# The last batch of an attention block: statistics by batch-statistics instructions from PSUM, output scaled by two engines, batch 14's copies on VectorE

## The chip, the cores and the metric

One Trainium2 chip, one core. The time is the device time of one execution in microseconds; lower is better. A core has TensorE (PE in the profile; its weight loads are PEld), VectorE (DVE), ScalarE (ACT), GpSimd (POOL) and SyncE (SP), which here issues all transfers between the core's memory (SBUF) and HBM. Each engine runs its own list of instructions in the order written; between engines, semaphores order the work. PE writes PSUM, which DVE and ACT can read and POOL cannot.

## What is computed

x has 16 batches of 512 rows and 128 columns. The layer is attention with 16 heads of 8 columns and rotary positions, then a matrix of signs, each with a layer norm after the residual:

```python
def _layernorm(x, axis=-1, eps=1e-05):
    m = jnp.mean(x, axis=axis, keepdims=True)
    v = jnp.var(x, axis=axis, keepdims=True)
    return (x - m) / jnp.sqrt(v + eps)
...
    x = _layernorm(x + _L0_attn_ref(x, L0_attn_wq, L0_attn_wk, L0_attn_wv, L0_attn_wo), axis=-1)
    x = _layernorm(x + _L0_ffn_ref(x, L0_ffn_weight), axis=-1)   # x @ sign(weight).T
```

The attention is softmax(q k^T / sqrt(8)) v per head, with a final projection wo.

## The kernel before

Work is counted in steps, numbered by `at`. A stage is one batch and one group of four heads; it has 8 steps, so the 16 batches have 64 stages and 512 steps. A step has two heads at one tile of 128 keys. Four steps are a block, and PE and ACT walk block by block (the chain of `if` tests at the top of each block puts in the rarer work of that block).

For each step PE computes scores twice: once in `r_ps` (a ring of four PSUM banks), from which DVE takes the row maxima (line 781), and, 16 steps later, shifted by the maxima in `t_ps` (three banks), from which ACT takes the exponential (line 683). PE then multiplies the probabilities with the values into `o_ps` (line 518). So the maxima end 16 steps before the exponentials: from step 496 on DVE has no maxima left, while ACT has exponentials until step 511.

The rest of a batch follows some 50 steps behind its start. For batch b: DVE inverts the denominators, POOL multiplies (`att_n`), PE projects (`mixed_heads`, line 546, in the ring), ACT copies the result to `mixed` (line 712), POOL adds x (`x_mixed`, line 943), PE multiplies half by half with `w_x` (`layer_out`, line 573, two halves in two ring banks), ACT copies each half to `z` (line 718), POOL squares it (line 950), DVE sums the squares (line 806), and POOL makes the rstd and `y` (lines 912 to 921). `w_x` holds two matrices side by side, so that each row comes out as two vectors of 128: z0 = the centred result of both layers before the second norm, and z1 = the centred row after the first sum. With s0 and s1 their mean squares, the two norms together are z0 / sqrt(s0 + EPS*s1 + EPS*EPS). For batch 14 these steps fall at: `mixed` at step 500, `z` at steps 508 and 512.

Batch 15, the last, has nothing behind it to hide in and takes a shorter path without HBM. At step 504 PE makes the denominators of its first two head groups (line 551) and DVE inverts them (line 794). After the last values PE makes, from `o_sum`, the denominators of the other two (line 658), tile by tile of 128 rows, DVE inverts them (line 812), and DVE (tile 0) or POOL (tiles 1 to 3) multiplies (lines 815 and 960). PE sums x and the heads for tile t in ring bank t: `last_x` (line 554) and `last_heads` (line 562); `last_z_full` counts the tiles. ACT copies the tile (256 columns: z0 and z1) to `last_z` (line 743). DVE squares it (line 821) and sums the squares (line 824). After two tiles DVE makes s0 + EPS*s1 + EPS*EPS (lines 826 to 830), and POOL raises it to the power -1/2 (line 965, `last_rstd`). When the sums of all four tiles are made, DVE scales z0 into `y` (line 836), and SP stores two tiles at a time (line 459). POOL's `normalise(14)` stands in its list ahead of its multiplications of batch 15.

Of the kernel before, what the change touches and what calls it, by code (L numbers as in the profile page):

```python
# [163 lines left out]
def body(nc, x_t, wq_t, wk_t, wv_t, wo_rows, wo_last, den_rows, wf, rope_tab, ident_in, y_out):  # L164
# [8 lines left out]
    with ExitStack() as ctx:  # L173
# [65 lines left out]
        den_sel = sb("den_sel", [P, P])  # L239
        last_rcp = sb("last_rcp", [P, 2, SEQ])  # L240
        last_att = sb("last_att", [P, 2, SEQ])
        last_z = sb("last_z", [P, TILES, 2, D])
        last_sq = sb("last_sq", [P, TILES, 2, D])
        last_sums = sb("last_sums", [P, TILES, 2])
        last_var = sb("last_var", [P, 3, TILES])
        last_rstd = sb("last_rstd", [P, TILES])

        t_ps = ps("t_ps", [P, T_BANKS, SEQ])
# [58 lines left out]
        last_att_ready = sem("last_att_ready")  # L307
        last_tile_ready = sem("last_tile_ready")
        last_z_full = sem("last_z_full")
        last_z_read = sem("last_z_read")  # L310
        last_sq_ready = sem("last_sq_ready")
        last_sums_ready = sem("last_sums_ready")
        last_var_ready = sem("last_var_ready")
        last_rstd_ready = sem("last_rstd_ready")
        last_y_ready = sem("last_y_ready")

        FIRST_STEPS, ROPE_STEPS, MSPLIT_STEPS, NORM_STEPS = 7, 7, 4, 5
        SETUP_CONST, SETUP_ALL = 1, 8
# [21 lines left out]
        def _(sp):  # L340
# [114 lines left out]

            for half in range(2):
                ts = slice(2 * half, 2 * half + 2)
                sp.wait_ge(last_y_ready, 2 * half + 2)
                sp.dma_start(y_out[BATCH - 1].rearrange("(t p) d -> p t d", p=P)[:, ts, :], y[:, 1, ts, :]) \
                    .then_inc(y_out_done[1], 16)  # L460
            sp.wait_ge(y_out_done[0], BATCH // 2 * 16)
# [209 lines left out]
        @block.scalar  # L671
        def _(act):
            qk_banks, value_banks, mixed_banks, out_banks = \
                ring_banks("qk"), ring_banks("value"), ring_banks("mixed"), ring_banks("out")
            maxima_banks, shifted_banks = t_banks("maxima"), t_banks("shifted")

            def exp(step, h):
                m, k = stage_of(step)
                c, u = divmod(k, PAIRS)
                act.wait_ge(t_full, 2 * step + 2 - h)  # L680
                if k % PAIRS == 0 and m:
                    act.wait_ge(pv_done, (m - 1) * TILES + c + 1)
                act.activation(probs[:, c, u, h, :], t_ps[:, next(shifted_banks), :], ACT.Exp, scale=SCALE).then_inc(p_ready, 1)  # L683

            act.wait_ge(first_v_full, 1)
            act.copy(v_nat[:, 0, :, :], o_ps[:, :].rearrange("p (t d) -> p t d", d=D)).then_inc(v_read, 1)

            for at in range(FIRST, LAST, BLOCK):
                if (m := maxima_at(at)) is not None:
                    act.wait_ge(maxima_full, m + 1)  # L690
                    if m >= 2:
                        act.wait_ge(mrow_done[m % 2], (m // 2) * 32)
                    act.copy(max_t[:, m % 2, :], t_ps[0:6 * MAXIMA, next(maxima_banks), 0:P // 2].bitcast(bf16)) \
                        .then_inc(maxima_read, 1)
                for side, b in enumerate((query_at(at), key_at(at))):
                    if b is not None:
                        act.wait_ge(qk_full, (b - 1) * 2 + side + 1)
                        if b > 2:
                            act.wait_ge(rope, rope_count(b - 2, 1, 2))
                            act.wait_ge(swap_done[b % 2], ((b - 1) // 2) * 32)  # L700
                        act.copy(qk_raw[:, b % 2, side, :], r_ps[:, next(qk_banks), :]).then_inc(qk_read, 1)  # L701
                if (b := value_at(at)) is not None:
                    act.wait_ge(v_full, b)
                    if b >= 3:
                        act.wait_ge(v_staged, (b - 2) * GROUPS)
                    act.copy(v_nat[:, b % 3, :, :], r_ps[:, next(value_banks), :].rearrange("p (t d) -> p t d", d=D)) \
                        .then_inc(v_read, 1)
                if (b := mixed_at(at)) is not None:
                    act.wait_ge(mixed_full, b + 1)
                    if b:  # L710
                        act.wait_ge(x_mixed_ready, b)
                    act.copy(mixed[:, :], r_ps[:, next(mixed_banks), :]).then_inc(mixed_read, 1)  # L712
                for half in range(2):
                    if (b := out_at(at, half)) is not None:
                        act.wait_ge(z_full, 2 * b + half + 1)
                        if b:
                            act.wait_ge(norm, b * NORM_STEPS)
                        act.copy(z[:, 2 * half:2 * half + 2, :, :],  # L718
                                 r_ps[:, next(out_banks), :].rearrange("p (t a d) -> p t a d", a=2, d=D)).then_inc(z_read, 1)
                for step in range(at, at + BLOCK - 1):  # L720
                    if shifted_step(step) is not None:
                        exp(step, 1)
                        exp(step, 0)
                if (m := stage_at(at, 2, 0)) is not None and m % 2 == 0:
                    j = m // 2
                    act.wait_ge(pv_done, (m + 2) * TILES)
                    if j >= 2:
                        act.wait_ge(o_out_done[j % 2], j // 2 * 16)
                    act.copy(o_sum[:, j % 2, :], o_ps[:, :]).then_inc(o_read, 1)
                if shifted_step(at + BLOCK - 1) is not None:  # L730
                    exp(at + BLOCK - 1, 1)
                    exp(at + BLOCK - 1, 0)
                for n, dst in ((0, wf_cen[:, :]), (1, w_x[:, 0, :])):
                    if at == -12 + 4 * n:
                        act.wait_ge(w_full, n + 1)
                        act.copy(dst, o_ps[:, 0:D]).then_inc(w_read, 1)
                if at == -4:
                    act.wait_ge(w_full, 3)
                    act.copy(w_last[:, :, :].rearrange("p q n -> p (q n)"), o_ps[:, :]).then_inc(w_read, 1)

            for t in range(TILES):
                act.wait_ge(last_z_full, t + 1)
                act.copy(last_z[:, t, :, :], r_ps[:, t, 0:2 * D].rearrange("p (a d) -> p a d", d=D)).then_inc(last_z_read, 1)

        @block.vector
        def _(dve):
            score_banks = ring_banks("score")

            def first_batch(side, step, half):
                c = slice(half * SEQ // 2, (half + 1) * SEQ // 2)  # L750
# [38 lines left out]
            for at in range(FIRST, LAST):  # L789
                if (step := score_step(at)) is not None:  # L790
                    score_maxima(step)
                if first_dens_at(at):
                    dve.wait_ge(last_dens_full, 1)
                    dve.reciprocal(last_rcp[:, 0, :], r_ps[:, dens_bank, :]).then_inc(last_rcp_ready, 1)
# [22 lines left out]
            for half in range(2):  # L817
                ts = slice(2 * half, 2 * half + 2)
                for t in (2 * half, 2 * half + 1):
                    dve.wait_ge(last_z_read, t + 1)  # L820
                    dve.tensor_tensor(last_sq[:, t, :, :], last_z[:, t, :, :], last_z[:, t, :, :], ALU.mult) \
                        .then_inc(last_sq_ready, 1)
                    dve.wait_ge(last_sq_ready, t + 1)
                    dve.tensor_reduce(last_sums[:, t, :], last_sq[:, t, :, :], AX.X, ALU.add).then_inc(last_sums_ready, 1)
                dve.wait_ge(last_sums_ready, 2 * half + 2)
                dve.tensor_scalar(last_var[:, 0, ts], last_sums[:, ts, 1], EPS / D, EPS * EPS, ALU.mult, ALU.add) \
                    .then_inc(last_var_ready, 1)
                dve.tensor_scalar(last_var[:, 1, ts], last_sums[:, ts, 0], 1.0 / D, None, ALU.mult).then_inc(last_var_ready, 1)
                dve.wait_ge(last_var_ready, 3 * half + 2)
                dve.tensor_tensor(last_var[:, 2, ts], last_var[:, 0, ts], last_var[:, 1, ts], ALU.add) \  # L830
                    .then_inc(last_var_ready, 1)
            dve.wait_ge(y_out_done[1], (BATCH // 2 - 1) * 16)
            for half in range(2):
                dve.wait_ge(last_rstd_ready, half + 1)
                for t in (2 * half, 2 * half + 1):
                    dve.tensor_scalar(y[:, 1, t, :], last_z[:, t, 0, :], last_rstd[:, t:t + 1], None, ALU.mult) \
                        .then_inc(last_y_ready, 1)

        @block.gpsimd
        def _(pool):  # L840
# [120 lines left out]
                                   last_rcp[:, 1, P * t:P * t + P], ALU.mult).then_inc(last_att_ready, 1)  # L961
            for half in range(2):
                ts = slice(2 * half, 2 * half + 2)
                pool.wait_ge(last_var_ready, 3 * half + 3)
                pool.tensor_tensor(last_rstd[:, ts], last_var[:, 2, ts], minus_half[:, ts], ALU.pow) \
                    .then_inc(last_rstd_ready, 1)

# [33 lines left out]
```

## Time and profile before

| | |
|---|---|
| median of 3 executions | 719.79 us (718.35 to 720.86) |
| the profiled execution | 718.37 us |
| its span in the trace | 716.6 us |
| busy share of the span: PE, DVE, ACT, POOL | 95%, 92%, 85%, 56% |

The page describes one execution. The span runs from the first to the last event that the trace has; the profiled execution's own time is 1.8 us longer. Busy shares are means over the whole span. In a timeline each row is a start and a duration in us, an engine, a line of the kernel, an operation with output and input, a count (x6: six merged), and in brackets the idle time before it with what ended it. PE counts a matmul in fp32 as several instructions.

### The profile page before, as it was taken

To read this page: it belongs to the slowest core of one execution; us is meant where nothing else is said; L and a number is where in the kernel's file an instruction comes from. 1 tells how busy PE (TensorE), PEld (TensorE's weight loads), DVE (VectorE), ACT (ScalarE), POOL (GpSimd) and SP (SyncE) were. 2 spreads that over 40 slices of the span, in tenths; PEclk is the share of its full clock that TensorE was granted. 3 is DMA by queue.
4 is the path that set the end of the run, shared out by engine and by line. 5 is a ranking of instruction groups with operands and counts; after the bars stand their busy time and mean duration, and the time that the engine had idled before them with its cause. 6 is when DMAs were issued, how large, how long until landed. Compare 5 with 4: busy or idle time off the path is not lost.

```text
span 716.6 us, 14388 instructions
## 1 busy us (share of the span) xinstructions
PE 680.5 (95%) x4552; PEld 197.4 (28%) x4552; DVE 662.5 (92%) x1121; ACT 606.5 (85%) x1219; POOL 402.2 (56%) x688
## 2 busy tenths in 40 slices
PE   4799999999999999999999999999999999999996
PEld 1222222222222222222222222222223222222223
DVE  4599999999999999999999999999999999999935
ACT  1049899999998999998999999999999999989893
POOL 4175447384656747465674847567583856632323
PEclk9579999999999999999999999999999999999999
DMA  4615442535444352543445264444526344432101
GB/s 148 175 48 154 127 130 74 171 95 165 119 145 123 109 170 77 177 125 129 125 125 164 64 177 124 130 134 147 140 64 188 103 151 117 146 95 61 53 13 30
DMA packets 73397, 86.22 MB, mean 120 GB/s; under 512 B 15302, under 2 KB 49094, under 8 KB 73322
## 3 DMA queue, kind: packets, MB, share of 16 engines
q1 hardware_dynamic: 73322, 85.30, 40.3%
q8 instruction: 37, 0.61, 0.4%
q14 instruction: 38, 0.31, 0.2%
HBM read 38.83 MB, written 37.72 MB: 107 GB/s over the span
## 4 chain that ended last, share of the span: by engine, by line
PE 70%; DVE 20%; ACT 5%; issue 3%; DMA 1%; SPq 0%; POOL 0%; POOLq 0%; DVEq 0%; ACTq 0%
PE o_ps L518 27%; DVE neg_max L781 16%; PE r_ps L502 15%; PE t_ps L493 15%; ACT probs L683 5%; PE r_ps L573 4%; PE r_ps L533 2%; PE r_ps L546 2%; DVE sums L806 2%; PE t_ps L540 1%; PE r_ps L528 1%; DVE last_rcp L812 0%; DMA qk_scr<-parts 0%; DMA wq<-wq_t 0%; DMA qk_slot<-qk_scr 0%
## 5 line engine op out<-in xcount | busy, mean ns | idle before, releaser
L781 DVE TENSOR_REDUCE neg_max<-r_ps 128x1 f32<-128x512 f32 x1024 | 620.5, 678 | 26.7 <-PE r_ps L502 22.3
L683 ACT ACTIVATE probs<-t_ps 128x512 f32<-128x512 f32 x1024 | 539.9, 604 | 43.7 <-PE t_ps L493 34.4
L493 PE MATMUL t_ps<-qk_slot 51*128 51x512 bf16 x1024 | 301.6, 383 | 11.5 <-ACT probs L683 9.1
L502 PE MATMUL r_ps<-qk_slot 48*128 48x512 bf16 x1024 | 298.4, 388 | 12.4 <-DMA qk_slot<-qk_scr 8.1
L518 PE MATMUL o_ps<-probs,v_slot 128*32 128x512 f32 x2048 | 272.5, 604 | 0.0
L493 PEld LDWEIGHTS t_ps<-qk_slot 51*128 51x128 bf16 x1024 | 71.3, 93 | 205.7 <-ACT probs L683 193.5
L502 PEld LDWEIGHTS r_ps<-qk_slot 48*128 48x128 bf16 x1024 | 73.2, 94 | 168.0 <-issue 72.7
L872 POOL TENSOR_TENSOR rope_b<-qk_swap,cos_sin 128x512 f32<-128x512 f32 x30 | 38.2, 1274 | 64.4 <-DMA qk_swap<-qk_raw 64.4
L518 PEld LDWEIGHTS o_ps<-probs,v_slot 128*32 128x32 f32 x2048 | 40.4, 108 | 80.6 <-issue 78.7
L891 POOL CAST max_parts<-neg_max 128x16 bf16<-128x16 f32 x64 | 12.7, 198 | 73.8 <-DVE neg_max L781 73.6
L912 POOL TENSOR_SCALAR var<-sums 128x4 f32<-128x4 f32 x15 | 2.9, 193 | 79.0 <-DVE sums L806 79.0
L869 POOL TENSOR_TENSOR rope_a<-qk_raw,cos_sin 128x512 f32<-128x512 f32 x30 | 38.8, 1294 | 2.0 <-ACT qk_raw L701 2.0
L874 POOL TENSOR_TENSOR rope_r<-rope_a,rope_b 128x512 f32<-128x512 f32 x30 | 38.3, 1276 | 0.1
L950 POOL TENSOR_TENSOR sq<-z 128x512 f32<-128x512 f32 x30 | 31.2, 1039 | 9.4 <-ACT z L718 8.9
L943 POOL TENSOR_TENSOR x_mixed<-mixed,x_all 128x512 f32<-128x512 f32 x15 | 19.2, 1280 | 30.7 <-ACT mixed L712 30.7
L879 POOL TENSOR_TENSOR rope_rest<-rope_r,parts 128x512 f32<-128x512 f32 x30 | 34.8, 1159 | 2.4
L883 POOL TENSOR_TENSOR parts<-rope_rest,parts 128x512 bf16<-128x512 f32 x30 | 34.8, 1160 | 0.3
L701 ACT COPY qk_raw<-r_ps 128x512 f32<-128x512 f32 x30 | 17.6, 585 | 19.7 <-PE r_ps L528 19.1
L573 PE MATMUL r_ps<-w_x,x_mixed 128*128 128x256 f32 x120 | 33.9, 405 | 0.0
L806 DVE TENSOR_REDUCE sums<-sq 128x4 f32<-128x512 f32 x30 | 20.3, 675 | 7.4 <-POOL sq L950 7.4
L938 POOL TENSOR_TENSOR att_n<-att 128x512 f32<-128x512 f32 x15 | 19.1, 1272 | 10.7 <-DMA att<-rcp_scr 10.7
L573 PEld LDWEIGHTS r_ps<-w_x,x_mixed 128*128 128x128 f32 x120 | 20.3, 189 | 8.9 <-issue 6.4
(92 smaller groups left out, 399.6 us busy)
## 6 DMA issues: line engine op xcount, KB each, us to landing
qk_slot<-qk_scr SPq DMA_DIRECT2D x256, 96.0 KB, 2.5
qk_scr<-parts SPq DMA_DIRECT2D x32, 384.0 KB, 3.1
qk_scr<-parts SPq DMA_DIRECT2D x32, 256.0 KB, 3.2
qk_swap<-qk_raw SPq DMA_DIRECT2D x30, 256.0 KB, 3.8
o_scr<-o_sum SPq DMA_DIRECT2D x30, 256.0 KB, 2.0
x_all<-x_t SPq DMA_DIRECT2D x16, 256.0 KB, 2.8
qk_scr<-parts SPq DMA_DIRECT2D x32, 128.0 KB, 3.1
att<-o_scr SPq DMA_DIRECT2D x15, 256.0 KB
```

The costliest lines, as they stand in the source:

```text
L493: pe.matmul(t_ps[:, bank, :], qk_slot[rows, m % SLOTS, 1, u, P * c:P * c + P], qk_slot[rows, m % SLOTS, 0, u, :], start=True, stop=True).t ...
L502: pe.matmul(r_ps[:, ring_bank("score"), :], qk_slot[rows, m % SLOTS, 0, u, P * c:P * c + P], qk_slot[rows, m % SLOTS, 1, u, :], start=True ...
L518: mm = pe.matmul(o_ps[32 * j:32 * j + 32, :], v_slot[:, m % V_SLOTS, c, j, :], probs[:, c, j // 2, j % 2, :], start=(c == 0 and m % 2 == 0 ...
L573: mm = pe.matmul(r_ps[:, bank, 2 * D * i:2 * D * i + 2 * D], x_mixed[:, ts], w_x[:, :, :].rearrange("p a d -> p (a d)"), start=True, stop= ...
L683: act.activation(probs[:, c, u, h, :], t_ps[:, next(shifted_banks), :], ACT.Exp, scale=SCALE).then_inc(p_ready, 1)
L781: dve.tensor_reduce(neg_max[:, m % 3, h, u, c:c + 1], r_ps[:, next(score_banks), :], AX.X, ALU.max, negate=True).then_inc(s_read, 1)
L806: dve.tensor_reduce(sums[:, ts, :].rearrange("p t a -> p (t a)"), sq[:, ts, :, :].rearrange("p t a d -> p (t a) d"), AX.X, ALU.add) \
L869: op = pool.tensor_tensor(rope_a[:, :], qk_raw[:, b % 2, side, :], cos_sin[:, 0, :], ALU.mult)
L872: op = pool.tensor_tensor(rope_b[:, :], qk_swap[:, b % 2, side, :], cos_sin[:, 1, :], ALU.mult)
L874: op = pool.tensor_tensor(rope_r[:, :], rope_a[:, :], rope_b[:, :], ALU.add)
L879: op = pool.tensor_tensor(rope_rest[:, :], rope_r[:, :], parts[:, side, 0, :], ALU.subtract)
L883: op = pool.tensor_tensor(parts[:, side, 2, :], rope_rest[:, :], parts[:, side, 1, :], ALU.subtract)
```

## The change

Three edits. The steps of batch 14 that copy `mixed` and the two halves of `z` out of PSUM move from ACT's list to DVE's (at the same steps, ahead of DVE's other work of that step). For batch 15 the copies to `last_z`, the squares and the sums are gone; DVE runs on each tile two `bn_stats` (one for z0 and one for z1, 128 columns each, straight from PSUM) and two `bn_aggr`, which yield mean and variance; z0 and z1 are centred, so the variance is the mean square. That leaves two small instructions per half for the sum under the root instead of three. The output is scaled from PSUM, tiles 0 and 2 by DVE and tiles 1 and 3 by ACT (an ACTIVATE with function Copy and a per-row scale), each with a semaphore of its own; SP waits for both ahead of each store.

```diff
@@ sync, end
-                sp.wait_ge(last_y_ready, 2 * half + 2)
+                for ready in last_y_ready:
+                    sp.wait_ge(ready, half + 1)
@@ scalar, in the block
-                if (b := mixed_at(at)) is not None:
+                if (b := mixed_at(at)) is not None and b < BATCH - 2:
...
-                    if (b := out_at(at, half)) is not None:
+                    if (b := out_at(at, half)) is not None and b < BATCH - 2:
@@ scalar, end
-            for t in range(TILES):
-                act.wait_ge(last_z_full, t + 1)
-                act.copy(last_z[:, t, :, :], r_ps[:, t, 0:2 * D].rearrange("p (a d) -> p a d", d=D)).then_inc(last_z_read, 1)
+            act.wait_ge(y_out_done[1], (BATCH // 2 - 1) * 16)
+            for t in (1, 3):
+                act.wait_ge(last_rstd_ready, t // 2 + 1)
+                act.activation(y[:, 1, t, :], r_ps[:, t, 0:D], ACT.Copy, scale=last_rstd[:, t:t + 1]).then_inc(last_y_ready[1], 1)
@@ vector, in the loop over steps, behind the maxima
+                if mixed_at(at) == BATCH - 2:
+                    dve.wait_ge(mixed_full, BATCH - 1)
+                    dve.wait_ge(x_mixed_ready, BATCH - 2)
+                    dve.tensor_copy(mixed[:, :], r_ps[:, late_mixed_bank, :]).then_inc(mixed_read, 1)
+                for half in range(2):
+                    if out_at(at, half) == BATCH - 2:
+                        dve.wait_ge(z_full, 2 * (BATCH - 2) + half + 1)
+                        dve.wait_ge(norm, (BATCH - 2) * NORM_STEPS)
+                        dve.tensor_copy(z[:, 2 * half:2 * half + 2, :, :],
+                                        r_ps[:, late_out_banks[half], :].rearrange("p (t a d) -> p t a d", a=2, d=D)) \
+                            .then_inc(z_read, 1)
@@ vector, end, for each tile t
-                    dve.wait_ge(last_z_read, t + 1)
-                    dve.tensor_tensor(last_sq[:, t, :, :], last_z[:, t, :, :], last_z[:, t, :, :], ALU.mult) \
-                        .then_inc(last_sq_ready, 1)
-                    dve.wait_ge(last_sq_ready, t + 1)
-                    dve.tensor_reduce(last_sums[:, t, :], last_sq[:, t, :, :], AX.X, ALU.add).then_inc(last_sums_ready, 1)
-                dve.wait_ge(last_sums_ready, 2 * half + 2)
-                dve.tensor_scalar(last_var[:, 0, ts], last_sums[:, ts, 1], EPS / D, EPS * EPS, ALU.mult, ALU.add) \
+                    dve.wait_ge(last_z_full, t + 1)
+                    for kind in range(2):
+                        part = r_ps[:, t, D * kind:D * kind + D]
+                        dve.bn_stats(last_stats[:, t, kind, :], part).then_inc(last_stats_ready, 1)
+                    for kind in range(2):
+                        dve.wait_ge(last_stats_ready, 2 * t + kind + 1)
+                        dve.bn_aggr(last_mv[:, t, kind, :], last_stats[:, t, kind, :]).then_inc(last_sums_ready, 1)
+                dve.wait_ge(last_sums_ready, 4 * half + 4)
+                dve.tensor_scalar(last_var[:, 0, ts], last_mv[:, ts, 1, 1], EPS, EPS * EPS, ALU.mult, ALU.add) \
                     .then_inc(last_var_ready, 1)
-                dve.tensor_scalar(last_var[:, 1, ts], last_sums[:, ts, 0], 1.0 / D, None, ALU.mult).then_inc(last_var_ready, 1)
-                dve.wait_ge(last_var_ready, 3 * half + 2)
-                dve.tensor_tensor(last_var[:, 2, ts], last_var[:, 0, ts], last_var[:, 1, ts], ALU.add) \
+                dve.wait_ge(last_var_ready, 2 * half + 1)
+                dve.tensor_tensor(last_var[:, 1, ts], last_var[:, 0, ts], last_mv[:, ts, 0, 1], ALU.add) \
                     .then_inc(last_var_ready, 1)
@@ vector, behind both halves
-            for half in range(2):
-                dve.wait_ge(last_rstd_ready, half + 1)
-                for t in (2 * half, 2 * half + 1):
-                    dve.tensor_scalar(y[:, 1, t, :], last_z[:, t, 0, :], last_rstd[:, t:t + 1], None, ALU.mult) \
-                        .then_inc(last_y_ready, 1)
+            for t in (0, 2):
+                dve.wait_ge(last_rstd_ready, t // 2 + 1)
+                dve.tensor_scalar(y[:, 1, t, :], r_ps[:, t, 0:D], last_rstd[:, t:t + 1], None, ALU.mult) \
+                    .then_inc(last_y_ready[0], 1)
```

POOL's power reads the sum at its new place and waits for two small instructions per half instead of three.

## Rows read from the trace of the kernel before

**Rows 1.** The page: span, and granted TensorE clock in 40 slices.

```profile
span 716.6 us, 14388 instructions
...
PEclk9579999999999999999999999999999999999999
```

**Rows 2.** The waits, 684 to 717 us: total us, times, longest.

```profile
PEld t_ps L493 <- ACT probs L683: 9.9, 15, 0.8
```

**Rows 3.** ACT's timeline: start us, us, engine, line, operation, count, idle before.

```profile
687.45 0.60 ACT L712 COPY mixed<-r_ps 128x512 f32<-128x512 f32 x1
687.93 3.01 ACT L683 ACTIVATE probs<-t_ps 128x512 f32<-128x512 f32 x6
...
692.67 3.11 ACT L683 ACTIVATE probs<-t_ps 128x512 f32<-128x512 f32 x6 [0.29 <-PE t_ps L493]
...
697.10 0.58 ACT L718 COPY z<-r_ps 128x512 f32<-128x512 f32 x1
697.59 3.05 ACT L683 ACTIVATE probs<-t_ps 128x512 f32<-128x512 f32 x6
...
702.03 0.58 ACT L718 COPY z<-r_ps 128x512 f32<-128x512 f32 x1
703.91 0.58 ACT L729 COPY o_sum<-o_ps 128x512 f32<-128x512 f32 x1 [1.30 <-PE o_ps L518]
...
710.48 0.37 ACT L743 COPY last_z<-r_ps 128x256 f32<-128x256 f32 x1 [0.49 <-PE r_ps L562]
```

**Rows 4.** PE's timeline, the same stretch.

```profile
687.28 0.73 PE L493 MATMUL t_ps<-qk_slot 51*128 51x512 bf16 x3
...
692.25 0.60 PE L493 MATMUL t_ps<-qk_slot 51*128 51x512 bf16 x3
...
697.00 0.60 PE L493 MATMUL t_ps<-qk_slot 51*128 51x512 bf16 x3
```

**Rows 5.** DVE's timeline, end of the kernel.

```profile
703.76 0.69 DVE L806 TENSOR_REDUCE sums<-sq 128x4 f32<-128x512 f32 x1 [4.24 <-POOL sq L950]
705.16 0.96 DVE L812 RECIPROCAL last_rcp<-t_ps 128x128 f32<-128x128 f32 x1 [0.71 <-PE t_ps L658]
...
708.86 0.36 DVE L821 TENSOR_TENSOR last_sq<-last_z 128x256 f32<-128x256 f32 x1
709.25 0.42 DVE L824 TENSOR_REDUCE last_sums<-last_sq 128x2 f32<-128x256 f32 x1
709.59 0.41 DVE L821 TENSOR_TENSOR last_sq<-last_z 128x256 f32<-128x256 f32 x1
...
712.54 0.17 DVE L826 TENSOR_SCALAR last_var<-last_sums 128x2 f32<-128x2 f32 x1
712.61 0.16 DVE L828 TENSOR_SCALAR last_var<-last_sums 128x2 f32<-128x2 f32 x1
712.81 0.16 DVE L830 TENSOR_TENSOR last_var<-last_var 128x2 f32<-128x2 f32 x1
...
713.78 0.48 DVE L836 TENSOR_SCALAR y<-last_z,last_rstd 128x128 f32<-128x128 f32 x2 [0.40 <-POOL last_rstd L965]
```

**Rows 6.** POOL's timeline, the two powers.

```profile
711.00 0.81 POOL L965 TENSOR_TENSOR last_rstd<-last_var,minus_half 128x2 f32<-128x2 f32 x1 [1.48 <-DVE last_var L830]
713.05 0.69 POOL L965 TENSOR_TENSOR last_rstd<-last_var,minus_half 128x2 f32<-128x2 f32 x1 [1.23 <-DVE last_var L830]
```

**Rows 7.** SP's timeline, the stores of the last batch.

```profile
713.40 1.25 SPq L459 DMA_DIRECT2D y_out<-y  x2
```

**Rows 8.** DVE's instruction groups by shape, whole run: busy us, mean ns, idle.

```profile
L781 DVE TENSOR_REDUCE neg_max<-r_ps 128x1 f32<-128x512 f32 x1024 | 620.5, 678 | 26.7 <-PE r_ps L502 22.3 <-POOL max_parts L891 4.4
...
L812 DVE RECIPROCAL last_rcp<-t_ps 128x128 f32<-128x128 f32 x3 | 2.7, 935 | 0.7 <-PE t_ps L658 0.7
...
L757 DVE TENSOR_TENSOR first_a<-r_ps,cos_sin 128x256 f32<-128x256 f32 x4 | 1.5, 414 | 6.0 <-PE r_ps L580 6.0
```

**Rows 9.** ACT's instruction groups, whole run.

```profile
L736 ACT COPY w_x<-o_ps 128x128 f32<-128x128 f32 x1 | 0.3, 265 | 3.9 <-PE o_ps L642 3.9
```

More of the change, by code:

```diff
@@ L241, in body @@
         last_att = sb("last_att", [P, 2, SEQ])
[L242 to L245, printed above, removed]
+        last_stats = sb("last_stats", [P, TILES, 2, 6])
+        last_mv = sb("last_mv", [P, TILES, 2, 2])
+        last_var = sb("last_var", [P, 2, TILES])
         last_rstd = sb("last_rstd", [P, TILES])
@@ L309, in body @@
         last_z_full = sem("last_z_full")
-        last_z_read = sem("last_z_read")
-        last_sq_ready = sem("last_sq_ready")
+        last_stats_ready = sem("last_stats_ready")
         last_sums_ready = sem("last_sums_ready")
@@ L314, in body @@
         last_rstd_ready = sem("last_rstd_ready")
-        last_y_ready = sem("last_y_ready")
+        last_y_ready = [sem(f"last_y_ready_{n}") for n in ("dve", "act")]
         FIRST_STEPS, ROPE_STEPS, MSPLIT_STEPS, NORM_STEPS = 7, 7, 4, 5
@@ L747, in _ @@
             score_banks = ring_banks("score")
+            late_mixed_bank = list(ring_banks("mixed"))[-1]
+            late_out_banks = list(ring_banks("out"))[-2:]
             def first_batch(side, step, half):
@@ L963, in _ @@
                 ts = slice(2 * half, 2 * half + 2)
-                pool.wait_ge(last_var_ready, 3 * half + 3)
-                pool.tensor_tensor(last_rstd[:, ts], last_var[:, 2, ts], minus_half[:, ts], ALU.pow) \
+                pool.wait_ge(last_var_ready, 2 * half + 2)
+                pool.tensor_tensor(last_rstd[:, ts], last_var[:, 1, ts], minus_half[:, ts], ALU.pow) \
                     .then_inc(last_rstd_ready, 1)
```

## The prediction, made before the changed kernel was timed

> **What bounds the kernel now.** I read the page first: PE is at its upper clock in nearly all of the run (the level 9, below only in the first slices) [rows 1], and the long middle is not touched by any edit. Every edit acts in the last 30 us of a span of 716.6, so I read that stretch alone: its waits, then each engine's timeline, to see which engine the next one waits for.
>
> The stretch has two parts. Until step 511 PE and ACT lead each other by turns: PE's loads for the shifted scores wait 9.9 us in 15 pieces for the exponentials [rows 2], and ACT at the head of a block waits for PE. DVE has only a reciprocal and two sums there. Behind the last exponentials PE finishes the values, ACT copies `o_sum` after 1.30 us of idling for PE [rows 3], and batch 15's short path begins. In it DVE becomes the bound. The last tile's copy by ACT starts at 710.48 and ends at 710.85 [rows 3]; DVE comes to that tile only later, since its squares, sums and small instructions run without a real gap from 708.86 to 712.97 (712.81 + 0.16) [rows 5]. Then comes POOL's power, 713.05 to 713.74 [rows 6], then DVE's two scalings, 713.78 to 714.26 [rows 5], then the second store. All of the gain or loss must come out of three segments: the blocks until step 511, the 4.11 us on DVE, and the 0.48 us of scaling.
>
> **Batch 14's copies leave ACT.** Three blocks can be set side by side by the time from the head's first shifted-score matmul to the first of ACT's six exponentials. The block at step 500 has ACT's copy of `mixed` (687.45, 0.60): 687.28 to 687.93, 0.65 us. The block at 504 has no such copy: 692.25 to 692.67, 0.42 us, with ACT idle 0.29 before it, waiting for PE. The block at 508 has the first copy of `z`: 697.00 to 697.59, 0.59 us [rows 3, 4]. Without the copy ACT still can't start before 0.42, so a copy of 0.6 us gives back only 0.65 - 0.42 = 0.23 and 0.59 - 0.42 = 0.17, together 0.40 us. The distance from head to head says the same: 692.25 - 687.28 = 4.97 with the copy, 697.00 - 692.25 = 4.75 without [rows 4]. The second copy of `z` (702.03) stands behind the last exponential; ACT idles 1.30 us after it until PE has finished the values [rows 3], so its removal gives nothing. Bounds: nothing, if PE alone sets the pace, to the copies' own issue distance, 0.48 for `mixed` (687.93 - 687.45) and 0.49 for `z` (697.59 - 697.10) [rows 3], together 0.97. I take 0.40.
>
> **The same copies on DVE.** DVE is past its maxima. A read of 512 columns from PSUM takes it 678 ns in the maxima [rows 8]; I take 0.68 for a copy. Bounds: ACT's 0.58 [rows 3] and 0.69, the sum of 512 squares from SBUF [rows 5]. `mixed`: behind the waiting copy on DVE's list stands the reciprocal of step 504, whose matmul PE runs later anyway; POOL's `x_mixed` has a whole block of room. First `z`: behind it are the second `z` and the sums. The second `z` waits for PE at about 702.0 and now stands ahead of the first half's sum; both that sum (0.69) and the second then fit: copy to 702.7, first sum to 703.4, second sum after POOL's squares, some 0.1 later than 703.76 relative to PE. DVE idled 0.71 us ahead of the next instruction on the path, the reciprocal at 705.16 [rows 5]. So it is hidden by that idling, and would cost from 0.71 us of delay on. PE's `last_x` waits for the copy of `z` too, but PE is busy with values until shortly before ACT copies `o_sum` at 703.91 [rows 3], over 1 us after the copy's end at 702.7. POOL's `normalise(14)` ends about 0.1 later relative to PE; it holds POOL's multiplication for tile 1, and DVE reaches that tile much later. Cost 0.
>
> **Statistics.** Tile by tile before: square, wait, sum. The rows give two distances on DVE: an instruction that depends on its forerunner starts some 0.02 to 0.03 after its end (708.86 + 0.36 = 709.22, next 709.25); one that doesn't starts 0.08 ahead of its end (709.25 + 0.42 = 709.67, next 709.59) [rows 5]. No row shows bn_stats or bn_aggr. If bn_stats streams once like a sum, its price lies on the line through 678 ns for 512 columns [rows 8] and 420 ns for 256 [rows 5]: 1.01 ns a column, so 0.29 us for 128. Bounds: 0.16, a DVE instruction on two columns [rows 5], and 0.94, the reciprocal of 128 columns, which works on each element for longer [rows 8]. I take 0.29, as it is a pass over a row like the sum. bn_aggr reads six numbers: 0.17 as the 128x2 rows, bounds 0.16 and 0.42 (a sum of 256) [rows 5].
>
> Reading PSUM rather than SBUF costs DVE nothing in this trace: a product of 256 columns takes 414 ns with one operand in PSUM [rows 8] and 0.41 in SBUF [rows 5].
>
> The Trainium skill (VectorE: DVE Perf Modes, section The TRN2 errata) gives the fixed part of a VectorE instruction as 58 cycles from SBUF and 120 from PSUM. That is 65 ns more for each of the eight bn_stats, an estimate of 0.5 us in all, and would put the time half a microsecond above my forecast. The rows for the product of 256 columns speak against it.
>
> One tile: bn_stats at 0 and 0.21; bn_aggr at 0.42; the second bn_aggr waits for the second bn_stats (ends 0.50) and starts at 0.52. The next tile starts 0.08 on (two small ones 0.07 apart, 712.54 and 712.61 [rows 5]), at 0.60. Second tile: its last bn_aggr at 1.12, ending 1.29. Then the two small ones, each dependent: 1.31 to 1.48 and 1.50 to 1.66; the next half can start at 1.58. Two halves: 1.58 + 1.66 = 3.24 us against 4.11. Gain 0.87 us.
>
> Is DVE still the bound, or the tiles' arrival? Without ACT's copy the last tile is ready at 710.48 in the old time, 710.08 in the new. DVE, starting at 708.86 - 0.40 = 708.46, comes to it at 708.46 + 1.58 + 0.60 = 710.64. DVE still is, by 0.56 us, which is all that cheaper statistics could add.
>
> **Scaling.** The last half: two on DVE, 0.48 us [rows 5], become one each on DVE and ACT. ACT's copy of 128 columns from PSUM takes 265 ns [rows 9]; I take 0.27, gain 0.21. Bounds 0.27 and 0.48, where nothing is gained. The first half's scalings (DVE's behind all statistics, as before, at about 711.7) and its store are done ahead of the second; the two stores' readiness stays some 0.9 us apart, as before (1.25 us from the start of the first issue to the end of the second [rows 7]). The extra semaphore of SP costs nothing I can see. Nothing stands behind ACT's new waits.
>
> The Trainium skill (ScalarE: Activation LUTs, section What ACT_TABLE_LOAD costs) says that each per-partition pointer operand adds about 93 ns to an ACTIVATE. By that the gain here would be an estimate of 0.12, and the time 0.09 later. The trace has no such ACTIVATE.
>
> POOL's powers stay: 0.81 and 0.69 [rows 6].
>
> **Sum.** 0.40 + 0.87 + 0.21 = 1.48 us. The profiled execution of 718.37 would become 716.89 (span 716.6 to 715.1). It lies 1.42 below the median of the runs, 719.79; the median would become 718.3.
>
> **Rivals.**
> 1. *The copies were worth their full length, and statistics are short.* For it: ACT runs without a gap from 687.45 through the six exponentials [rows 3]. Against: the idle 0.29 in the block without a copy. Worth 0.97 - 0.40 = 0.57, and 0.56 until the arrival binds: 2.6 us, 717.2.
> 2. *The statistics give nothing.* Sixteen instructions replace eight; if bn_stats takes 0.39 instead of 0.29 and bn_aggr 0.17, 8 x 0.10 = 0.80 of the 0.87 is gone: 719.1. If the copies give nothing either, since PE alone sets the pace, 719.5. Same to within what can be told.
> 3. *bn_stats becomes the bound: slower.* The place is DVE's list between the last reciprocal and POOL's power. At 0.94, the reciprocal's price for 128 columns [rows 8], it costs 0.65 more eight times: 5.2 us, 723.5. The balance tips at 0.29 + 1.48 / 8 = 0.48 us each, and becomes visible at 0.29 + (1.48 + 2.16) / 8 = 0.75. For it: it produces six numbers, not one. Against: maxima, sums and products all cost about one ns a column.
>
> **How the numbers follow.** Forecast 0.70, rival 1 0.12, rival 2 0.12, rival 3 0.06. What a measurement of this kernel can tell from no change is about 0.3%, 2.2 us. The forecast is 0.21% faster, so it counts as within 0.3%, with some of its chance (0.08) beyond that by the spread of executions. Faster 0.12 + 0.08 = 0.20; slower 0.06; within 0.74. The range: the three executions lie from 1.44 below to 1.07 above their median, and the unknown prices run from 717.2 to 719.5; with a half of that spread beyond either end I take 716.7 to 720.4.
>
> **What would show it.** In the block at 508 ACT idles about 0.3 us ahead of its six exponentials, and head to head is 4.75 in both blocks. bn_stats near 0.29, bn_aggr near 0.17, DVE busy without gaps for 3.2 us from its last reciprocal to its last small instruction. ACT's scaling ends 0.3 after the power. It would be wrong if bn_stats takes over 0.4, if DVE waits for tiles between statistics, or if DVE's sum of batch 14 pushes the reciprocal of tile 0.

## The result

The changed kernel took 718.32 us (median of 22 executions, 717.28 to 720.06), the kernel before 719.76 (22 executions, 718.33 to 721.3). The ratio is 0.9984 with a 95% interval of 0.9977 to 0.9991: faster by 0.16%, or 1.15 us, between 0.65 and 1.66. The medians lie 1.44 us apart. The prediction was 718.3 us, and 1.48 us of gain.

One profiled execution hides this. From the page of the changed kernel:

```profile
span 716.4 us, 14393 instructions
...
PEclk8569999999999999999999999999999999999999
```

The span is 716.4 us against 716.6 [rows 1]: 0.2 us. A table by stretch shows why. The columns are the stretch, its length, busy time and instructions of PE, its weight loads, DVE, ACT and POOL, the granted clock of PE, the DMA share and GB/s. First the kernel before:

```profile
10.00:30.00 20.00, 9.65 (x27) 2.64 (x25) 11.95 (x30) 1.75 (x3) 4.95 (x7) 0.64 0.54 167
30.00:60.00 30.00, 29.57 (x128) 9.87 (x127) 27.46 (x47) 15.17 (x32) 17.30 (x28) 0.73 0.39 112
```

The changed kernel:

```profile
10.00:30.00 20.00, 7.78 (x21) 1.93 (x20) 11.88 (x27) 1.66 (x3) 4.91 (x8) 0.60 0.54 168
30.00:60.00 30.00, 29.61 (x124) 9.43 (x123) 27.41 (x46) 14.31 (x31) 17.32 (x28) 0.70 0.36 105
```

From 10 to 60 us PE was granted 0.60 and 0.70 in this execution and 0.64 and 0.73 in the other; afterwards both clock rows stay at their highest digit. No edit touches that stretch, and no other shows a difference in clock. The changed kernel came to its block of step 500 at 688.46, the kernel before at 687.28 [rows 4], 1.18 us later. Over all ten profiled executions of this study that moment lies between 686.94 (mean granted clock 0.980) and 689.95 (0.975), with 689.54 at 0.972: it goes with the clock at the start only in part, and what else is in it I have not settled. The difference arises early: ACT's copy of `mixed` for batch 0 starts at 110.19 us in the kernel before and at 111.33 in the changed one, and between 109.84 and 112.86 in all ten; from there to block 500's head all ten need 577.08 to 577.17 us. That head lies ahead of every edit, so I measure everything from it. Behind the last scaling only the second store follows, 2.34 us to the end of the span before and 2.32 in the changed kernel.

PE's timeline of the changed kernel (start, duration, engine, line, operation, count, idle before), the heads of the blocks at 500, 504 and 508, the second half's matmul of batch 14 and the first of batch 15:

```profile
688.46 0.73 PE L492 MATMUL t_ps<-qk_slot 51*128 51x512 bf16 x3
...
693.21 0.60 PE L492 MATMUL t_ps<-qk_slot 51*128 51x512 bf16 x3
...
697.96 0.60 PE L492 MATMUL t_ps<-qk_slot 51*128 51x512 bf16 x3
...
701.64 1.13 PE L572 MATMUL r_ps<-w_x,x_mixed 128*128 128x256 f32 x4
...
704.56 1.13 PE L553 MATMUL r_ps<-w_x,x_all 128*128 128x256 f32 x4
```

From head to head 4.75 and 4.75 us, where the kernel before had 4.97 and 4.75 [rows 4]; 697.96 to 701.64 is 3.68. ACT's timeline of the same kernel:

```profile
688.48 0.26 ACT L692 COPY max_t<-t_ps 48x128 bf16<-48x128 bf16 x1
688.88 4.45 ACT L682 ACTIVATE probs<-t_ps 128x512 f32<-128x512 f32 x8
693.63 3.11 ACT L682 ACTIVATE probs<-t_ps 128x512 f32<-128x512 f32 x6 [0.29 <-PE t_ps L492]
...
698.38 3.10 ACT L682 ACTIVATE probs<-t_ps 128x512 f32<-128x512 f32 x6 [0.30 <-PE t_ps L492]
...
704.70 0.58 ACT L728 COPY o_sum<-o_ps 128x512 f32<-128x512 f32 x1 [1.86 <-PE o_ps L517]
...
713.71 0.37 ACT L743 ACTIVATE y<-r_ps,last_rstd 128x128 f32<-128x128 f32 x1 [1.19 <-POOL last_rstd L978]
```

ACT's copies of `mixed` and `z` are gone. ACT's exponentials of the blocks at 504 and 508 start 0.42 us after the block's head, after 0.29 and 0.30 of waiting for PE: the two blocks now look alike. The copy of `o_sum` waits 1.86 for PE instead of 1.30 [rows 3]: the second copy of `z` has turned into waiting. Now DVE's timeline (BATCH_NORM_STATS2 is bn_stats, BATCH_NORM_AGGREGATE is bn_aggr):

```profile
702.81 0.69 DVE L802 COPY z<-r_ps 128x512 f32<-128x512 f32 x1 [4.06 <-PE r_ps L572]
703.42 0.68 DVE L819 TENSOR_REDUCE sums<-sq 128x4 f32<-128x512 f32 x1
704.66 0.69 DVE L819 TENSOR_REDUCE sums<-sq 128x4 f32<-128x512 f32 x1 [0.56 <-POOL sq L963]
705.95 0.96 DVE L825 RECIPROCAL last_rcp<-t_ps 128x128 f32<-128x128 f32 x1 [0.60 <-PE t_ps L657]
...
708.83 0.90 DVE L825 RECIPROCAL last_rcp<-o_ps 128x128 f32<-128x128 f32 x1
709.64 0.43 DVE L836 BATCH_NORM_STATS2 last_stats<-r_ps 128x6 f32<-128x128 f32 x2
709.98 0.30 DVE L839 BATCH_NORM_AGGREGATE last_mv<-last_stats 128x2 f32<-128x6 f32 x2
710.20 0.46 DVE L836 BATCH_NORM_STATS2 last_stats<-r_ps 128x6 f32<-128x128 f32 x2
710.58 0.30 DVE L839 BATCH_NORM_AGGREGATE last_mv<-last_stats 128x2 f32<-128x6 f32 x2
...
712.20 0.30 DVE L839 BATCH_NORM_AGGREGATE last_mv<-last_stats 128x2 f32<-128x6 f32 x2
...
712.74 0.16 DVE L844 TENSOR_TENSOR last_var<-last_var,last_mv 128x2 f32<-128x2 f32 x1
712.82 0.35 DVE L849 TENSOR_SCALAR y<-r_ps,last_rstd 128x128 f32<-128x128 f32 x1
713.71 0.35 DVE L849 TENSOR_SCALAR y<-r_ps,last_rstd 128x128 f32<-128x128 f32 x1 [0.54 <-POOL last_rstd L978]
```

The second `z` copy and both sums fit in ahead of the first reciprocal, which waits 0.60 us for PE where it waited 0.71 [rows 5]. From 709.64 to 712.90 DVE works on the statistics without an idle time: 3.26 us instead of 4.11. A pair of bn_stats takes 0.43 to 0.49 here, a pair of bn_aggr 0.30. POOL's power:

```profile
712.98 0.70 POOL L978 TENSOR_TENSOR last_rstd<-last_var,minus_half 128x2 f32<-128x2 f32 x1 [0.92 <-DVE last_var L844]
```

It ends at 713.68; DVE's and ACT's scaling both start at 713.71 and end at 714.06 and 714.08, 0.40 us after the power, where two on DVE needed 0.52 (713.74 to 714.26) [rows 5, 6].

### The profile page after: what moved, and what is told of

It reads as the page before. It is cut to its first block, busy times and chain, and to the rows that moved or that the text cites. A ratio compares the mean times of both kernels' runs of the same rounds, so it can differ in the third digit from the quotient of the medians.

```text
span 716.4 us, 14393 instructions
## 1 busy us (share of the span) xinstructions
PE 679.5 (95%) x4552; PEld 197.0 (27%) x4552; DVE 665.0 (93%) x1128; ACT 604.6 (84%) x1214; POOL 401.7 (56%) x688
## 4 chain that ended last, share of the span: by engine, by line
PE 70%; DVE 21%; ACT 5%; issue 3%; DMA 1%; SPq 0%; POOLq 0%; POOL 0%; DVEq 0%; ACTq 0%
PE o_ps L517 27%; DVE neg_max L783 16%; PE t_ps L492 15%; PE r_ps L501 15%; ACT probs L682 5%; PE r_ps L572 4%; PE r_ps L532 2%; PE r_ps L545 2%; DVE sums L819 2%; PE t_ps L539 1%; PE r_ps L527 1%; DVE last_rcp L825 0%; DMA qk_scr<-parts 0%; DMA wq<-wq_t 0%; DMA qk_slot<-qk_scr 0%
## 5 line engine op out<-in xcount | busy, mean ns | idle before, releaser
L717 ACT COPY z<-r_ps 128x512 f32<-128x512 f32 x28 | 16.4, 585 | 6.0 <-PE r_ps L572 6.0
```

## The experiments

Each row of this table comes from one profile: block 500 and block 508 are the times from the block's head to the next block's head, and to the second half's matmul; statistics run from DVE's first to the end of its last small instruction; scaling from the end of POOL's second power to the end of the last scaling; the whole from block 500's head to that end.

| kernel | block 500 | block 508 | statistics | scaling | whole |
|---|---|---|---|---|---|
| before | 4.97 | 3.86 | 4.11 | 0.52 | 26.98 |
| changed | 4.75 | 3.68 | 3.26 | 0.40 | 25.62 |
| e1, copies back on ACT | 4.97 | 3.86 | 3.25 | 0.40 | 26.01 |
| e2, before with copies twice | 5.45 | 4.35 | 4.18 | 0.53 | 28.03 |
| e3, all scaling on DVE | 4.74 | 3.69 | 3.25 | 0.65 | 25.85 |
| e4, statistics from SBUF | 4.74 | 3.68 | 3.24 | 0.40 | 25.60 |
| e7, squares and sums back | 4.75 | 3.69 | 4.11 | 0.41 | 26.48 |
| e6, ACT does tile 1 | 4.75 | 3.69 | 2.87 | 0.40 | 25.23 |
| e8, e6 and PE's order | 4.75 | 3.68 | 2.87 | 0.40 | 25.23 |

The parts between these repeat within 0.01 us in all of them, though the second copy of `z`, which some edits move or double, falls in one of them: block 504 4.75, from the second half's matmul to batch 15's first 2.91, from there to the first reciprocal 1.39, from there to the first statistic 3.70, from the last small instruction to the end of the power 0.77. That is what makes a tenth of a microsecond readable in a kernel whose executions lie up to 3 us apart.

**e1: batch 14's copies back on ACT.**

```diff
-                if (b := mixed_at(at)) is not None and b < BATCH - 2:
+                if (b := mixed_at(at)) is not None:
...
-                    if (b := out_at(at, half)) is not None and b < BATCH - 2:
+                    if (b := out_at(at, half)) is not None:
...
-                if mixed_at(at) == BATCH - 2:
-                    dve.wait_ge(mixed_full, BATCH - 1)
...
```

> The changed kernel with batch 14's three copies back on ACT; everything else as changed. Theory (ACT waits for PE anyway): the block with the copy of mixed goes from 4.75 to 4.97 us from head to head, the one with the first z copy from 3.68 to 3.86 (first shifted-score matmul to the second half's matmul), the second z copy costs nothing: 0.40 us in all. Rival 1 (copies worth their whole length): 0.97 us. Rival 2 (PE alone sets the pace): 0. The time from DVE's last reciprocal to the end doesn't change (3.26 us of statistics, 0.40 of scaling).

The two blocks went to 4.97 and 3.86, and nothing else moved: 0.39 us in all. The second copy of `z` cost 0.00 (2.91 against 2.92 from the second half's matmul to batch 15's first). Its time (717.14 in one execution, the shortest of this study's single ones) is not its merit: it came to block 500 at 686.94, 1.5 us ahead of the changed kernel.

**e2: the copies twice.** The kernel before, with a spare copy ahead of each of the three.

```diff
+                    if b == BATCH - 2:
+                        act.copy(extra[:, 0, :], r_ps[:, bank, :])
                     act.copy(mixed[:, :], r_ps[:, bank, :]).then_inc(mixed_read, 1)
...
+                        if b == BATCH - 2:
+                            act.copy(extra[:, 1 + half, :], r_ps[:, bank, :])
```

> The kernel before, with each of batch 14's three copies done twice by ACT (the first into a spare tile). Theory: the slack of 0.29 us in ACT's wait for PE is already used up by the first copy, so the second copy of mixed and of the first z cost their whole issue distance, 0.5 us each (block 4.97 to about 5.46, and 3.86 to about 4.35), while the doubled second z copy still hides in ACT's 1.30 us of waiting for PE's values: about 1.0 us in all. Rival (PE alone sets the pace): nothing moves. Rival (every copy on the path): 1.5 us.

ACT's timeline of this kernel:

```profile
690.12 0.60 ACT L715 COPY extra<-r_ps 128x512 f32<-128x512 f32 x1
690.60 0.60 ACT L716 COPY mixed<-r_ps 128x512 f32<-128x512 f32 x1
691.08 3.02 ACT L684 ACTIVATE probs<-t_ps 128x512 f32<-128x512 f32 x6
...
705.67 0.59 ACT L724 COPY extra<-r_ps 128x512 f32<-128x512 f32 x1
706.15 0.59 ACT L725 COPY z<-r_ps 128x512 f32<-128x512 f32 x1
707.55 0.59 ACT L736 COPY o_sum<-o_ps 128x512 f32<-128x512 f32 x1 [0.81 <-PE o_ps L519]
```

The blocks took 5.45 and 4.35, 0.48 and 0.49 more, the full distance of two instructions; the third pair only shortened ACT's wait from 1.30 to 0.81. So the first copy of a block costs 0.2 and the second 0.5: the first is partly paid from the 0.29 us in which ACT would wait for PE, the second has nothing left. PE alone does not set the pace. The hidden third copy did leave a trace: it delays batch 14's norm on POOL, hence POOL's multiplication for tile 1, and the statistics took 4.18 instead of 4.11. The whole grew by 1.05.

**e3: the four scalings on DVE.**

```diff
...
-            for t in (0, 2):
+            for t in range(TILES):
                 dve.wait_ge(last_rstd_ready, t // 2 + 1)
...
```

> The changed kernel with all four scalings from PSUM on DVE. One takes 350 ns there; two overlap by 0.08, so the last half takes 0.04 + 0.62 = 0.66 us from the end of POOL's power instead of 0.40 with two engines and 0.52 in the kernel before: 0.26 later than the changed kernel. If the 350 ns were a disturbance of the one profile and PSUM cost nothing, 0.52 as before.

It took 0.65 us from the power to the end. Scaling from PSUM on one engine would have been 0.13 slower than the kernel before had it from SBUF (0.52); the second engine turns that into 0.12 faster. Why the same instruction is longer, e5 shows.

**e4: bn_stats from SBUF.**

```diff
+            for t in range(TILES):
+                act.wait_ge(last_z_full, t + 1)
+                act.copy(last_z[:, t, :, :], r_ps[:, t, 0:2 * D].rearrange("p (a d) -> p a d", d=D)).then_inc(last_z_read, 1)
...
-                        part = r_ps[:, t, D * kind:D * kind + D]
+                        part = last_z[:, t, kind, :]
```

> The changed kernel with ACT copying each tile of the last batch to SBUF and DVE's bn_stats reading it there; the scaling still reads PSUM. Theory (DVE is the bound, the tiles' arrival is not): a copy of 0.37 us ahead of each tile costs nothing. If PSUM costs bn_stats nothing, DVE's 3.26 us stay. If a PSUM source costs VectorE 65 ns an instruction (the Trainium skill, VectorE: DVE Perf Modes, The TRN2 errata), each bn_stats gets shorter by that and the eight save up to 0.5 us. If the arrival were the bound: 0.4 us longer.

3.24 us against 3.26. A copy of 0.37 us ahead of each tile cost nothing, since DVE comes to the tiles late, and reading SBUF instead of PSUM gave 0.02 for eight instructions. So what saved 0.85 us is what DVE executes, and not that ACT's copy is gone.

**e5: single prices.** The changed kernel, and behind its last scaling a list of instructions that each wait for the one before.

```diff
+                            if kind == 0:
+                                op = dve.tensor_scalar(probe_out[:, 0:n_col], src, last_rstd[:, 0:1], None, ALU.mult)
+                            elif kind == 1:
+                                op = dve.tensor_copy(probe_out[:, 0:n_col], src)
+                            elif kind == 2:
+                                op = dve.tensor_tensor(probe_out[:, 0:n_col], src, x_all[:, BATCH - 1, 0:n_col], ALU.mult)
+                            else:
+                                op = dve.bn_stats(probe_six[:, :], src)
...
+                        if kind == 0:
+                            op = act.copy(dst, src)
+                        elif kind == 1:
+                            op = act.activation(dst, src, ACT.Copy, scale=SCALE)
+                        else:
+                            op = act.activation(dst, src, ACT.Copy, scale=last_rstd[:, 1:2])
```

> The changed kernel with a list of single instructions behind its last scaling, each waiting for the one before, on DVE (scaling by a per-row operand, copy, product, bn_stats; 128 and 256 columns; from PSUM and from SBUF) and then on ACT (COPY, ACTIVATE Copy with a constant scale, with a per-row scale; 128 and 256 columns from PSUM). It is some 15 us longer for that. On ACT: the per-row scale costs about 0.1 us over COPY at both sizes if it is the operand's price; if the operation is what costs, the constant scale costs as much.

Its instruction groups by shape; `r_ps` is in PSUM, `x_all` in SBUF; the last number ahead of the second bar is the mean in ns:

```profile
L882 DVE TENSOR_SCALAR probe_out<-r_ps,last_rstd 128x256 f32<-128x256 f32 x2 | 1.0, 484 | 0.1
L762 ACT ACTIVATE probe_act<-r_ps,last_rstd 128x256 f32<-128x256 f32 x2 | 0.9, 474 | 0.1
L888 DVE BATCH_NORM_STATS2 probe_six<-r_ps 128x6 f32<-128x256 f32 x2 | 0.9, 432 | 0.1
...
L886 DVE TENSOR_TENSOR probe_out<-x_all 128x256 f32<-128x256 f32 x2 | 0.9, 426 | 0.1
L884 DVE COPY probe_out<-r_ps 128x256 f32<-128x256 f32 x2 | 0.8, 424 | 0.1
L886 DVE TENSOR_TENSOR probe_out<-r_ps,x_all 128x256 f32<-128x256 f32 x2 | 0.8, 424 | 0.1
L760 ACT ACTIVATE probe_act<-r_ps 128x256 f32<-128x256 f32 x2 | 0.8, 383 | 0.1
...
L762 ACT ACTIVATE probe_act<-r_ps,last_rstd 128x128 f32<-128x128 f32 x2 | 0.7, 368 | 0.1
L882 DVE TENSOR_SCALAR probe_out<-x_all,last_rstd 128x256 f32<-128x256 f32 x2 | 0.7, 353 | 0.1
L882 DVE TENSOR_SCALAR probe_out<-r_ps,last_rstd 128x128 f32<-128x128 f32 x2 | 0.7, 352 | 0.1
...
L888 DVE BATCH_NORM_STATS2 probe_six<-r_ps 128x6 f32<-128x128 f32 x2 | 0.6, 299 | 0.1
L888 DVE BATCH_NORM_STATS2 probe_six<-x_all 128x6 f32<-128x128 f32 x2 | 0.6, 296 | 0.1
L884 DVE COPY probe_out<-x_all 128x256 f32<-128x256 f32 x2 | 0.6, 294 | 0.1
...
L882 DVE TENSOR_SCALAR probe_out<-x_all,last_rstd 128x128 f32<-128x128 f32 x2 | 0.6, 286 | 0.1
L760 ACT ACTIVATE probe_act<-r_ps 128x128 f32<-128x128 f32 x2 | 0.6, 277 | 0.1
```

Reading (b) holds. DVE's scaling from PSUM costs 352 - 286 = 66 ns more at 128 columns and 484 - 353 = 131 more at 256. Its copy behaves the same (424 against 294 ns at 256 columns). bn_stats shows 3 ns of difference at 128, the product (L886) 2 ns at 256. A fixed surcharge for PSUM, as the Trainium skill (VectorE: DVE Perf Modes, section The TRN2 errata) has it, does not fit these rows: it would be the same at 256 columns and in every kind of instruction. What differs is the price of a column: 128 more columns cost the scaling 353 - 286 = 67 ns from SBUF and 484 - 352 = 132 from PSUM. The Trainium skill (VectorE: DVE Perf Modes, section Why PSUM operands drop a tier) says that the mode that goes two elements a cycle by using both SBUF read ports is closed to an operand in PSUM, so that fp32 goes one element a cycle there. The doubled price of a column agrees with it. One bn_stats alone takes 299 ns at 128 columns and 432 at 256.

On ACT a constant scale costs 277 ns at 128 columns, the per-row scale 368: 91 ns for the operand, and 474 - 383 = 91 at 256 columns. The Trainium skill (ScalarE: Activation LUTs, section What ACT_TABLE_LOAD costs) has 93 ns for it; these rows agree to 2 ns.

**e7: squares and sums back**, the copies on DVE and the scaling on two engines kept. The edit puts the old text of the last batch's statistics and ACT's four copies back:

```diff
-                    dve.wait_ge(last_z_full, t + 1)
-                    for kind in range(2):
...
+                    dve.wait_ge(last_z_read, t + 1)
+                    dve.tensor_tensor(last_sq[:, t, :, :], last_z[:, t, :, :], last_z[:, t, :, :], ALU.mult) \
+                        .then_inc(last_sq_ready, 1)
+                    dve.wait_ge(last_sq_ready, t + 1)
+                    dve.tensor_reduce(last_sums[:, t, :], last_sq[:, t, :, :], AX.X, ALU.add).then_inc(last_sums_ready, 1)
```

> The changed kernel with the statistics of the kernel before: ACT's copies of 256 columns, squares, sums and three small instructions a half. The scaling stays on two engines from PSUM. Theory: from DVE's first statistic to its last small instruction 4.11 us instead of 3.26; batch 14's blocks stay at 4.75 and 3.68, the last scaling at 0.40. Rival (the parts are not additive): another sum.

4.11 us of statistics, 0.41 of scaling, the blocks as in the changed kernel. With e1 and e3 this takes the gain apart: 0.39 for the copies, 0.85 for the statistics, 0.12 for the scaling, together 1.36, which is 26.98 - 25.62. The parts add up. The 0.12 is the difference of the two scaling columns, 0.52 - 0.40; no run put the old scaling alone back. e7 puts the third small instruction back with the squares and sums, so the 0.85 covers both: the last half's small instructions took 0.43 us before (712.54 to 712.97 [rows 5]) and 0.37 in the changed kernel (712.53 to 712.90), so most of the 0.85 is the work on the tiles.

**e6: ACT makes tile 1's mean squares.** A try at the bound that is left, DVE's list. `stats(t)` stands for the text of one tile, `last_sum(half)` for the two small instructions.

```diff
+            act.wait_ge(last_z_full, 2)
+            for kind in range(2):
+                act.activation(last_sq[:, kind, :], r_ps[:, 1, D * kind:D * kind + D], ACT.Square, scale=D ** -0.5,
+                               accum_out=last_mv[:, 1, kind, 1:2]).then_inc(last_act_sums, 1)
...
+            stats(0)
+            stats(2)
+            dve.wait_ge(last_act_sums, 2)
+            last_sum(0)
+            stats(3)
+            last_sum(1)
```

> The changed kernel with tile 1's two mean squares made by ACT (Square, scaled by 1/sqrt(D), accumulated along the row) while DVE does tiles 0, 2 and 3. Theory (DVE's list is the bound behind the last reciprocal, by some 0.5 us ahead of the last tile's arrival): DVE loses 0.6 us of work, but then waits for PE's last tile, so about 0.5 us is gained from DVE's first bn_stats to its last small instruction (3.26 to about 2.75). Rival (the arrival of the tiles sets the end): nothing.

DVE's timeline of this kernel:

```profile
708.70 0.43 DVE L840 BATCH_NORM_STATS2 last_stats<-r_ps 128x6 f32<-128x128 f32 x2
709.04 0.30 DVE L843 BATCH_NORM_AGGREGATE last_mv<-last_stats 128x2 f32<-128x6 f32 x2
709.57 0.50 DVE L840 BATCH_NORM_STATS2 last_stats<-r_ps 128x6 f32<-128x128 f32 x2 [0.23 <-PE r_ps L563]
709.99 0.30 DVE L843 BATCH_NORM_AGGREGATE last_mv<-last_stats 128x2 f32<-128x6 f32 x2
```

The theory held, at a smaller size: 3.26 became 2.87, 0.39 us instead of 0.5. One tile costs DVE 0.56 to 0.62; of that 0.23 came back as a wait of tile 2's bn_stats for PE. The kernel took 717.99 us (12 executions; ratio to before 0.9981, interval 0.9970 to 0.9992).

**e8: and PE's order.** PE adds the heads that are ready early for tiles 1 to 3 first.

```diff
-            last_heads(0, 1)
             last_heads(1, 0)
-            last_heads(1, 1)
             last_heads(2, 0)
-            last_heads(2, 1)
             last_heads(3, 0)
+            last_heads(0, 1)
+            last_heads(1, 1)
+            last_heads(2, 1)
             last_heads(3, 1)
```

> As e6_act_tile1, and PE adds the first two head groups for tiles 1, 2 and 3 ahead of the other two groups of tile 0, in the time in which it waits for DVE and POOL. The last tile arrives some 0.5 us earlier; DVE's list (about 2.6 us) is the bound again: 0.1 to 0.2 us better than e6_act_tile1, some 0.65 better than the changed kernel, and about 2.1 us (0.3%) better than the kernel before.

This missed. DVE's timeline:

```profile
709.65 0.50 DVE L840 BATCH_NORM_STATS2 last_stats<-r_ps 128x6 f32<-128x128 f32 x2
710.07 0.30 DVE L843 BATCH_NORM_AGGREGATE last_mv<-last_stats 128x2 f32<-128x6 f32 x2
710.52 0.50 DVE L840 BATCH_NORM_STATS2 last_stats<-r_ps 128x6 f32<-128x128 f32 x2
```

Tile 2's bn_stats start at 710.52, 0.87 us after tile 0's at 709.65, exactly as in e6 (708.70 to 709.57), and the statistics take the same 2.87. DVE's bn_aggr end at 710.37, so it stands 0.15 us ahead of tile 2, as it stood 0.23 in e6. PE's last 14 matmul instructions run from 707.73 to 711.03 without a gap, so the last tile is done 1.38 us after DVE's first bn_stats, where e6 had it after 1.69. The last tile did come 0.31 earlier. But with the heads of tiles 1 to 3 ahead of it, PE finishes tiles 0, 1 and 2 one after another only then, and tile 2 comes no earlier than before. My expectation had looked at the last tile alone. That DVE's first pair of bn_stats takes 0.50 instead of 0.43 here is not explained by any run; tile 2's pair, behind a wait for PE, took 0.50 in e6 too. The kernel took 717.86 us (12 executions; ratio to before 0.9973, interval 0.9963 to 0.9984). By the segments it is equal to e6, and the two intervals overlap, so I count them as one version: 25.23 us from block 500's head, 0.39 us better than the changed kernel and 1.75 better than the kernel before. Both are faster than the kernel before by their intervals; against the changed kernel only the segments show it.

## Why the prediction was right, and where a step missed

- *Where the gain can come from*: three segments, and only these moved. Shown by the parts between them, which repeat within 0.01 us.
- *Batch 14's copies, 0.40*: measured 0.39 to 0.40 (e1, and the changed kernel against before). The working, that a copy of 0.6 us gives back only what goes beyond ACT's wait for PE in the block without a copy, is shown by e2. The second `z` gave nothing, as said. Rival 1's half on the copies (0.97) is excluded.
- *The same copies on DVE, 0*: each takes 0.69 (0.68 assumed). The wait ahead of the first reciprocal fell from 0.71 to 0.60, the 0.1 that was foretold.
- *Statistics, 0.87*: measured 0.85. In the changed kernel the eight bn_stats take 278 ns in the median, 238 to 290 (0.29 assumed from the line through two sums; 299 when each waits for the one before, in e5), the eight bn_aggr 174 (0.17 assumed). Rival 2 needed 0.39 for a bn_stats, rival 3 more than 0.48; both fall. That DVE is the bound, not the arrival, is shown by e4. The 0.56 us of room was reckoned for the last tile alone, and for it the changed kernel has 0.48: PE's last matmul ends at 711.34 and DVE comes to the tile at 711.82. e6 shows that tile 2 waits as soon as DVE is quicker: taking one tile's work of 0.56 to 0.62 us off DVE gave 0.39.
- *Reading PSUM costs DVE nothing*: right for bn_stats, as for the product from which it was taken, and wrong for the scaling, for which the prediction did not ask the question: 350 ns instead of 283. It was hidden, since ACT's scaling beside it takes 367.
- *Scaling, 0.21*: measured 0.12. This is the mis-sized term. I priced ACT's scaling by a COPY of 265 ns; with a per-row scale it takes 367. The sentence on the pointer operand, which gave 0.12, was the better one. The DVE side was mis-sized too: at 265 ns on ACT, DVE's 350 would have set the end, 0.38 after the power and not the 0.3 that the prediction named as a sign (0.40 measured).
- *Sum, 1.48*: the segments give 1.36, the medians 1.44, the interval of the ratio 0.65 to 1.66. The segments are the measure of the mechanism. That the median came out at 718.32 beside a forecast of 718.3 is partly luck: by the segments the forecast gain was 0.12 us too high, and a median of executions that lie up to 3 us apart happened to make that up.

## What to carry to other kernels

A copy on an engine that leads and waits by turns is worth only what goes beyond its next wait: compare a stretch with the copy and one without. Where an operation is not in the trace, the line through two sizes of one that also streams once was good to about 0.01 us, but an operand that it adds (here a per-row scale) has a price of its own. When an execution varies more than the change is worth, measure from an event behind the variation; here the parts that no edit changed agreed to 0.01 us in ten profiles from such an event on.

## What the runs showed of the hardware that I had not expected

- bn_stats on 128 fp32 columns takes 299 ns from PSUM and 296 from SBUF (e5), and 432 from PSUM on 256: about as long as a sum of the same row (0.42 us on 256 [rows 5]), though it yields six numbers. From the start of the first tile to the start of the second DVE needed 0.73 us with a square and a sum (708.86 to 709.59 [rows 5]) and 0.56 with four batch-statistics instructions (709.64 to 710.20).
- The same scaling on DVE is 66 ns longer from PSUM at 128 columns and 131 ns at 256, while bn_stats and a product differ by 2 to 4 ns (e5).
- In e6 ACT's square of 128 columns with its sum along the row took 0.27 us and a further instruction of 0.20 to read the sum; they overlapped, so that two such pairs ended 0.62 us after the first began (708.71 to 709.33).
